# Norm factors ahead of the scatter on GpSimd, and row maxima split by upper halves

## The edit

On GpSimd, in a step's list, `norm_factor2` of a row moves from behind the select of head 0 to the end of the step before, behind `add_bias`; the first `scatter` moves from behind the select of head 2 to behind `norm_factors` in slot 3. On ScalarE, `normalise2` moves from slot 2 to slot 1, ahead of the copies `nmaxT_copy` and `oT_copy`, which stand at the head of slot 2. On VectorE the row maxima are reduced straight into part 0 of an fp32 tile with three parts; the parts are no longer cast to bf16, but the transpose and the subtractions read the upper 16 bits of each fp32 word. Two copies and two semaphores fall away with that, and `first_rest` now stands behind the last of the parts.

```diff
@@ -127,10 +127,7 @@
         Q = sb("Q", [128, 4, HEADS, T], BF16)
         K = sb("K", [128, 4, HEADS, T], BF16)
         V = sb("V", [128, 4, 2, HEADS, 32])
-        nmax3 = sb("nmax3", [128, 2, HEADS, 3])
-        nmax = sb("nmax", [128, 2, HEADS])
-        nmax_rest = sb("nmax_rest", [128, 2, HEADS])
-        nmax_parts = sb("nmax_parts", [128, 2, 2, PARTS, HEADS], BF16)
+        nmax = sb("nmax", [128, 2, 3, PARTS, HEADS])
         nmaxT = sb("nmaxT", [PARTS * HEADS, 2, T], BF16)
         P = sb("P", [128, HEADS, TRI])
         oT = sb("oT", [128, 2, T])
@@ -204,7 +201,7 @@
         third_out = [sem(f"third_out{n}") for n in range(2)]
         stack_in = [sem(f"stack_in{n}") for n in range(2)]
         nat_ps, max_sb = sem("nat_ps"), sem("max_sb")
-        nm_sb, nmp1, nmr1, nmp2, nmp3 = (sem(n) for n in ("nm_sb", "nmp1", "nmr1", "nmp2", "nmp3"))
+        nm_sb, nmp2, nmp3 = (sem(n) for n in ("nm_sb", "nmp2", "nmp3"))
         nmT_ps, nmT_sb = sem("nmT_ps"), sem("nmT_sb")
         max_in = [sem(f"max_in{n}") for n in range(2)]
         trn_ps, exp_sb, sel_sb, av_ps = sem("trn_ps"), sem("exp_sb"), sem("sel_sb"), sem("av_ps")
@@ -277,6 +274,10 @@
 
             return parts[:, c, 2 - n:4 + n:1 + 2 * n, :]
 
+        def upper(a):
+
+            return a.bitcast(BF16)[..., 1::2]
+
         def bass_diag(a):
 
             return bass.AP(a.tensor, a.offset, [list(a.ap[0]), [T, 2], [1, HALF]])
@@ -529,20 +530,22 @@
                                      oob_is_err=False).then_inc(scattered[b.r % 4], 16)
 
             def step(i):
-                b, r, q = i.lag(4), i.lag(6), i.lag(7)
+                b, u, q = i.lag(4), i.lag(5), i.lag(7)
                 for hd in range(HEADS):
                     if b.live():
                         keep_causal(b, hd)
-                    if hd == 0 and r.live():
-                        norm_factor2(r)
-                    if hd == 2 and q.live():
-                        scatter(q, 0)
-                    if hd == 3 and i.live():
-                        norm_factors(i)
+                    if hd == 3:
+                        if i.live():
+                            norm_factors(i)
+                        if q.live():
+                            scatter(q, 0)
                     if hd == 5 and q.live():
                         scatter(q, 1)
-                    if hd == 7 and i.live():
-                        add_bias(i)
+                    if hd == 7:
+                        if i.live():
+                            add_bias(i)
+                        if u.live():
+                            norm_factor2(u)
 
             pipeline(pool, step)
 
@@ -670,7 +673,7 @@
                         exp_scores(b, hd)
                     if hd == 0 and i.lag(1).live():
                         second_parts(i.lag(1))
-                    if hd == 2 and r.live():
+                    if hd == 1 and r.live():
                         normalise2(r)
                     if hd == 6:
                         if i.live():
@@ -739,33 +742,29 @@
             def row_max(b, hd):
 
                 wait(dve, nat_ps, b, per=HEADS, upto=hd + 1)
-                v.tensor_reduce(nmax3[0:HALF, b.r % 2, hd, :],
+                if hd == 0:
+                    wait(dve, nmT_ps, b.lag(2))
+                v.tensor_reduce(nmax[0:HALF, b.r % 2, :, 0, hd],
                                 ps[0:HALF, NAT + hd % 2, 0:TRI].rearrange("p (c s) -> p c s", c=3),
                                 AX.X, ALU.max, negate=True).then_inc(max_sb, 1)
 
 
-            def negate_max(b):
+            def second_max(b):
                 c = b.r % 2
                 wait(dve, max_sb, b, per=HEADS)
-                v.tensor_copy(nmax[0:HALF, 0, :], nmax3[0:HALF, c, :, 0])
-                v.tensor_tensor(nmax[0:HALF, 1, :], nmax3[0:HALF, c, :, 1], nmax3[0:HALF, c, :, 2], ALU.min).then_inc(nm_sb, 1)
-
-            def max_part0(b):
+                v.tensor_tensor(nmax[0:HALF, c, 1, 0, :], nmax[0:HALF, c, 1, 0, :], nmax[0:HALF, c, 2, 0, :],
+                                ALU.min).then_inc(nm_sb, 1)
+
+            def max_part1(b):
+                c = b.r % 2
                 wait(dve, nm_sb, b)
-                wait(dve, nmT_ps, b.lag(2))
-                v.tensor_copy(nmax_parts[0:HALF, b.r % 2, :, 0, :], nmax[0:HALF]).then_inc(nmp1, 1)
-
-            def max_rest(b):
-                wait(dve, nmp1, b)
-                v.tensor_tensor(nmax_rest[0:HALF], nmax[0:HALF], nmax_parts[0:HALF, b.r % 2, :, 0, :], ALU.subtract).then_inc(nmr1, 1)
-
-            def max_part1(b):
-                wait(dve, nmr1, b)
-                v.tensor_copy(nmax_parts[0:HALF, b.r % 2, :, 1, :], nmax_rest[0:HALF]).then_inc(nmp2, 1)
+                v.tensor_tensor(nmax[0:HALF, c, 0:2, 1, :], nmax[0:HALF, c, 0:2, 0, :], upper(nmax[0:HALF, c, 0:2, 0, :]),
+                                ALU.subtract).then_inc(nmp2, 1)
 
             def max_part2(b):
+                c = b.r % 2
                 wait(dve, nmp2, b)
-                v.tensor_tensor(nmax_parts[0:HALF, b.r % 2, :, 2, :], nmax_rest[0:HALF], nmax_parts[0:HALF, b.r % 2, :, 1, :],
+                v.tensor_tensor(nmax[0:HALF, c, 0:2, 2, :], nmax[0:HALF, c, 0:2, 1, :], upper(nmax[0:HALF, c, 0:2, 1, :]),
                                 ALU.subtract).then_inc(nmp3, 1)
 
             def third_parts(b):
@@ -924,9 +923,8 @@
                     v.memset(K[ROWS:MROWS, 2 * i.n:2 * i.n + 2], 1.0).then_inc(s_fill, 1)
                 turn((row_max, n, 5), (hits, r), (record_id, r))
                 turn((first_hit, r), (row_max, n, 6), (one_expert, r), (exp_sum, r))
-                turn((residual, u), (row_max, n, 7), (residual_stats, u), (negate_max, n), (residual_moments, u), (max_part0, n),
-                     (record_gate, r), (max_rest, n), (first_rest, i), (max_part1, n))
-                turn((max_part2, n))
+                turn((residual, u), (row_max, n, 7), (residual_stats, u), (second_max, n), (residual_moments, u), (max_part1, n),
+                     (record_gate, r), (max_part2, n), (first_rest, i))
 
             pipeline(dve, step)
 
@@ -1098,7 +1096,7 @@
                 wait(pe, nmT_sb, b.lag(1))
                 for n in range(2):
                     last = tp(ps[0:PARTS * HEADS, MID, n * HALF // 2:(n + 1) * HALF // 2].bitcast(BF16),
-                              nmax_parts[0:HALF, b.r % 2, n].rearrange("p s h -> p (s h)"), ident_bf[0:HALF, 0:HALF])
+                              upper(nmax[0:HALF, b.r % 2, n].rearrange("p s h -> p (s h)")), ident_bf[0:HALF, 0:HALF])
                 last.then_inc(nmT_ps, 1)
 
             def heads_transpose(b):
```

## The program it belongs to

```python
win = x[:, idx, :].reshape(B, Tp, K * F)
h = jnp.einsum('btd,du->btu', win, W) + b
...
q, k, v = (qkv[:, :, 0], qkv[:, :, 1], qkv[:, :, 2])
attn = jnp.einsum('bthd,bshd->bhts', q, k) * scale
attn = jnp.where(causal[None, None], -jnp.inf, attn)
attn = jax.nn.softmax(attn, axis=-1)
...
h = h + attn(layernorm(h))        # attn norms its input again and adds it back
G, idx = max(softmax(logits)), argmax(softmax(logits))
h = h + G * expert[idx](layernorm(h))
```

## Where the time went without the edit

| what | value |
|---|---|
| median of 3 runs | 606.0 us (605.38 to 606.32) |
| profiled execution, its own time | 606.83 us |
| its span in the trace | 605.1 us |
| mean granted clock of TensorE | 0.918 of full speed |
| busy, share of the span | PE 80%, PEld 66%, DVE 73%, ACT 59%, POOL 65% |
| first stage, 120 to 440 us | granted clock 1.00, TensorE busy 286.1 of 320 us |
| chain that ended last, by engine | POOL 23%, issue 23%, PE 20%, DVE 12%, ACT 7%, DMA 7% |

### One profiled run, no edit

The page is one execution under the profiler, slowest core; times in us unless marked ns, Lnnn a source line. Parts: engine busy times, 40 slices in busy tenths (PEclk is TensorE's granted clock), DMA queues, the critical chain, the costliest instruction groups (busy, mean ns, idle before and its releaser), DMA issues.

```text
span 605.1 us, 17544 instructions
## 1 busy us (share of the span) xinstructions
PE 483.5 (80%) x4393; PEld 400.7 (66%) x4393; DVE 442.3 (73%) x1685; ACT 358.9 (59%) x910; POOL 392.3 (65%) x766
## 2 busy tenths in 40 slices
PE   5788899898898899899889889999787517877660
PEld 4576787777777777777777777777564315666550
DVE  4666788888878888888887888888885444756650
ACT  1434677677676677667777677777766205544430
POOL 3213557776777776777777776677767423777774
PEclk9687999999999999999999999999999657877885
DMA  2333553533344433333344433333320035555530
GB/s 79 87 111 92 149 161 116 145 115 109 108 136 122 119 116 104 112 112 109 107 114 126 127 114 112 104 103 105 106 88 28 27 105 158 165 146 152 154 96 19
DMA packets 67456, 67.44 MB, mean 111 GB/s; under 512 B 35139, under 2 KB 58447, under 8 KB 67410
## 3 DMA queue, kind: packets, MB, share of 16 engines
q1 hardware_dynamic: 60498, 53.92, 32.0%
q0 software_dynamic: 6336, 12.47, 6.3%
q10 hardware_dynamic: 576, 0.53, 0.3%
HBM read 40.46 MB, written 26.48 MB: 111 GB/s over the span
## 4 chain that ended last, share of the span: by engine, by line
POOL 23%; issue 23%; PE 20%; DVE 12%; ACT 7%; DMA 7%; DVEq 2%; POOLq 2%; SPq 2%; ACTq 0%
PE ps L1039 6%; POOL rstd L492 5%; POOL rstd L514 4%; POOL P L477 4%; DMA out_dram<-y,tile_in 3%; ACT P L568 3%; PE ps L1019 3%; DVE z L806 2%; PE ps L1029 2%; DVEq L303 2%; PE ps L1127 2%; POOL base L502 2%; ACT qk L588 2%; POOL out_dram L553 2%; POOL bins L527 1%
## 5 line engine op out<-in xcount | busy, mean ns | idle before, releaser
L477 POOL TENSOR_SCALAR_AFFINE_SELECT P<-P 126x252 f32<-126x252 f32 x256 | 113.0, 453 | 80.8 <-ACT P L568 79.1
L742 DVE TENSOR_REDUCE nmax<-ps 126x3 f32<-126x378 f32 x256 | 137.7, 541 | 14.1 <-PE ps L1063 11.9
L568 ACT ACTIVATE P<-ps 126x378 f32<-126x378 f32 x256 | 121.0, 485 | 37.3 <-PE ps L1075 35.8
L553 POOL DMA_INDIRECT out_dram<-y,tile_in x70 | 69.9, 999 | 35.6 <-DVE y L982 18.0
L527 POOL DMA_INDIRECT bins<-rec,slot x64 | 69.3, 1082 | 29.9 <-issue 18.4
L1019 PE MATMUL ps<-tok_w_sb,xT 128*126 128x128 f32 x640 | 86.2, 285 | 1.4 <-DMA tok_b_sb<-in_L_tok_b_dram 1.4
L1019 PEld LDWEIGHTS ps<-tok_w_sb,xT 128*126 128x126 f32 x640 | 81.4, 202 | 2.0 <-DMA tok_b_sb<-in_L_tok_b_dram 1.8
L1073 PE MATMUL ps<-Q,K 99*126 99x252 bf16 x256 | 74.1, 290 | 0.6 <-ACT P L568 0.6
L1063 PE MATMUL ps<-causal,ident_bf 126*126 126x252 bf16 x256 | 70.5, 275 | 0.0
L1061 PE MATMUL ps<-K,Q 96*126 96x252 bf16 x256 | 70.3, 275 | 0.0
L1059 PE MATMUL ps<-K,Q 96*126 96x126 bf16 x256 | 58.2, 227 | 3.1 <-DMA K<-splits 1.6
(11 more groups left out here) (167 smaller groups left out, 1278.5 us busy)
## 6 DMA issues: line engine op xcount, KB each, us to landing
splits<-parts SPq DMA_DIRECT2D x96, 126.0 KB, 2.3
Q<-splits SPq DMA_DIRECT2D x96, 126.0 KB
K<-splits SPq DMA_DIRECT2D x96, 126.0 KB
tile_in<-bins SPq DMA_DIRECT2D x70, 129.0 KB, 2.1
xt<-in_x_dram SPq DMA_DIRECT2D x32, 128.0 KB, 2.5
out_dram<-y,tile_in POOLq DMA_INDIRECT x70, 2.2
experts<-in_L_ffn_W_dram SPq DMA_DIRECT2D x2, 512.0 KB
bins<-rec,slot POOLq DMA_INDIRECT x64, 3.3
```

Of the source, the lines that this page charges most:

```text
L477: g.affine_select(out=diag, in_=diag, compare_op=ALU.is_ge, fill=0.0, base=0, pattern=[[0, 2], [1, HALF]], channel_multiplier=-1).then_inc ...
L553: g.indirect_dma_start(out.rearrange("b t u -> (b t) u"), bass.IndirectOffsetOnAxis(ap=tile_in[:, t.r % RING, IDCOL:REC].bitcast(I32), axi ...
L568: a.activation(P[0:HALF, hd, :], ps[0:HALF, TRN + hd % 2, 0:TRI], ACT.Exp).then_inc(exp_sb, 1)
L742: v.tensor_reduce(nmax3[0:HALF, b.r % 2, hd, :], ps[0:HALF, NAT + hd % 2, 0:TRI].rearrange("p (c s) -> p c s", c=3), AX.X, ALU.max, negate ...
```

## Forecast, written ahead of the run

TensorE is busiest, but a ring run mostly by GpSimd orders each 13.5 us step. The scatter's gain and ScalarE's delay sum to 0 to 0.3 us more a step, about 3 us in all: 609 us, range 590 to 621.

## On the chip

New time over old: 1.0219, so slower.

The changed kernel takes 619.17 us (median of 4 runs, 617.0 to 620.17) against 605.69 us for the kernel before in the same series: 13.5 us more, ratio 1.0219 with a 95% interval of 1.0188 to 1.0251. That of before ran 606.83 us, 1.1 us above its median, so the two spans lie closer together than the medians.

The account below looks back on a forecast made before the run.

Parts of the forecast that it names:

- the scatter leaves the ring: On GpSimd, the first scatter (0.53 idle, 1.08 busy) moves behind the first factors: about 1.6 us a step, 50 over 32 rows.
- the ring: 13.5 us step's chain: head-7 exponential, select, bias, second factors, selects, scatter, head-3 select, first factors, z, q, k; mostly GpSimd.
- ScalarE stands from 339.6 to 341.4 us: ScalarE waits at the moved normalise2 for the second factors; 1.43 us of work formerly done during that wait comes afterwards.
- the select of head 3 starts no earlier than before: ScalarE is occupied until 344.2 to 344.6, so this select and the first factors start no earlier than 344.18.
- TensorE waits on for the copy of V: ScalarE's copy of V comes about 0.8 us later; TensorE, already waiting 0.76 us for it, waits longer.
- takes some of it up where it waits for z: Some 0.4 us of TensorE's longer wait for V is absorbed at its later wait for z.
- Sum: 0 to 0.3 us more a step, about 3 us in all: Net of all terms for the whole kernel, forecast at 609 us; chance of slower 0.50.
- the strongest way to a faster time: GpSimd's head-7 select and bias, undisturbed by casts, 0.4 us shorter each; factors 0.7 us sooner: 585 us; chance of faster 0.36.
- VectorE's saving is off the ring but for 0.1 us: About 0.7 us a row saved in small VectorE instructions, of which only 0.1 us counts on the ring.

## Review

### Why the prediction was right, and where its size was off

The forecast was 609 us in a range of 590 to 621, slower with a chance of 0.50; the kernel took 619.2 us against 605.7. The direction and the mechanism of a full step held, though the direction was called at even odds only; the size, 3 us instead of 13.5, did not, and the time lies 2 us inside the upper end of the range.

**The main cause.** normalise2 on ScalarE was moved ahead of two copies and the exponential of head 2, to a place where its factors are not ready. ScalarE works through its list in order, so everything behind it waits: in front of normalise2 it stood 65.1 us in the whole run, against 10.4 in the kernel before. With normalise2 alone put back the changed kernel takes 578.5 us, 27 us less than the kernel before: the move costs 40.7 us, the rest of the change gains 27.2, and 13.5 us of loss are left. With normalise2 alone moved, the kernel before takes 663.1 us. The Trainium skill, in "PSUM — Partial Sum Buffer", section "Engine vs sequencer instructions", states that ScalarE's, VectorE's and GpSimd's queues are strict FIFO (first in, first out); the trace agrees, as the copy of oT (the attention values' transposes read it), whose values TensorE had written at 342.6 us, started at 344.70, behind normalise2.

**Forecast: the scatter leaves the ring, about 1.6 us a step if nothing else held, and fits where GpSimd idles.** The ring is the closed chain of waits that sets the time of a step. The scatter did leave it: the idle time before the select of head 7 fell from 2.10 to 0.53 us in one step of each trace. With GpSimd's order alone changed a step takes 12.82 us instead of 13.70, so 0.9 us of the 1.6 is there to be had. With the row maxima changed as well it takes 12.75, and there TensorE is busy 95% of the time, which leaves little more. That 1.6 was too much does not show in the forecast's sum, since normalise2 in its new place ate the gain whole.

**Forecast: ScalarE stands from 339.6 to 341.4 us, and the select of head 3 starts no earlier than before.** Forecast wait 1.8 us, measured 1.97. Counted from the start of the bias, the select of head 3 began 5.41 us later before (338.77 to 344.18) and 5.53 us later after (327.13 to 332.66): the gain of the scatter was eaten whole, as foreseen.

**Forecast: TensorE waits on for the copy of V, and takes some of it up where it waits for z.** That TensorE waits longer was right; the instruction was another one, ahead of it. The transposes of oT, which stand before those of the normed records in TensorE's list, took the wait (1.2 to 39.0 us in the whole run), and the waits for z and for the normed records gave back 27.5 us.

**Forecast: "Sum: 0 to 0.3 us more a step, about 3 us in all". This is the step that failed.** A full step costs 0.18 us more (13.70 to 13.88), inside the forecast, 4.6 us over 25 steps, of which about 1.6 us fell in one step whose start ran at a lower clock (0.53 for 3.5 us). What was left out are the seven steps that empty the pipeline, from the last first factors to the last scatter. They cost 6.0 us more in the two traces (64.9 to 70.9 us), more than the 25 full steps together. In them no first factors are computed any more, so the ring, as read from the trace, is another: residual, its moments, second factors, normalise2, and then, because of the move, the copy of oT, its transposes, the records' transposes, the output projection and the next residual. ScalarE in two of these steps after the change:

```profile
474.61 0.88 ACT L641 ACTIVATE rec<-rec,neg_mz,rstd 126x128 f32<-126x128 f32 x2 [1.45 <-POOL neg_mz L517]
475.39 0.56 ACT L616 COPY oT<-ps 128x504 f32<-128x504 f32 x1
...
484.99 0.88 ACT L641 ACTIVATE rec<-rec,neg_mz,rstd 126x128 f32<-126x128 f32 x2 [2.74 <-POOL neg_mz L517]
485.77 0.56 ACT L616 COPY oT<-ps 128x504 f32<-128x504 f32 x1
```

and in the kernel before, where the copy of oT runs ahead of it:

```profile
464.26 0.58 ACT L613 COPY oT<-ps 128x504 f32<-128x504 f32 x1 [0.32 <-PE ps L1089]
464.74 0.49 ACT L568 ACTIVATE P<-ps 126x378 f32<-126x378 f32 x1
465.43 0.88 ACT L638 ACTIVATE rec<-rec,neg_mz,rstd 126x128 f32<-126x128 f32 x2 [0.20 <-POOL neg_mz L516]
```

That the place of normalise2 is what lengthens these steps is shown by two pairs of kernels that differ in nothing else, with one trace of each: moving it forward took the end of the pipeline from 64.9 to 71.0 us in the kernel before, and putting it back took it from 70.9 to 61.9 us in the changed kernel. The remaining difference, 13.5 us by the medians against 10.1 by the two spans, lies in which executions were profiled: the one after ran 2.2 us below its median, the one before 1.1 us above.

**Forecast, as the strongest way to a faster time: GpSimd's select of head 7 and its bias 0.4 us shorter each without the casts.** It did not come: they took 0.81 and 0.72 us after, as before.

**Forecast: VectorE's saving is off the ring but for 0.1 us.** In the kernel before it was: the row maxima alone change the time by a ratio of 0.9987 (0.9964 to 1.0010). The saving itself was larger than the 0.7 us a row of the forecast: VectorE's busy time fell by 33.7 us, 1.05 us a row. With normalise2 in its old place and the scatter off the ring the new row maxima are worth 8.5 us (586.97 to 578.46). Which wait they shorten there is not shown; by the two traces, which lie 5.3 us apart, 1.9 us fall in the 25 full steps and 1.8 in the steps that empty the pipeline.

### What to carry to other kernels

On an engine that works in order, an instruction that is put earlier in the list than its operand comes does not run earlier; it makes everything behind it late. Before moving one, look at what it waits for and at what runs during that wait: here 1.4 us of copies and exponential filled it for nothing, and one line turned a gain of 27 us into a loss of 13. Test the parts of a change apart, and count the steps that fill and empty a pipeline by themselves, since another ring may bind there.

### What the runs showed of the hardware that was not expected

The move of the second factors on GpSimd shifted which of its instructions meets VectorE, and left the sum as it was. Before, the power of the second factors took 1.18 us (340.35 to 341.53) beside VectorE's subtraction of two tensors in SBUF (L774, 340.27 to 340.95), and neg_m 0.19. After, neg_m takes 0.70 us, the power 0.72:

```profile
341.59 0.67 DVE L773 TENSOR_TENSOR parts<-rest,parts 128x504 bf16<-128x504 f32 x1
```

This subtraction runs from 341.59 to 342.26, and neg_m, two elements a partition, from 341.61 to 342.31. The Trainium skill, in "SBUF — State Buffer", section "SBUF: two separate sides", states that a VectorE instruction with two SBUF inputs and a GpSimd instruction that reads SBUF lock each other out for a whole instruction; the trace agrees, since neg_m ends 0.05 us after the subtraction and takes 0.19 us where none stands beside it. Whole, the second factors took 1.97 us before (339.83 to 341.80) and 2.02 after (341.61 to 343.63).

In the steps that empty the pipeline TensorE's granted clock is below full, a mean of 0.84 in the kernel before (427 to 492 us) and 0.80 after (432 to 503 us), with TensorE busy 44.0 of 65 and 47.3 of 71 us there; in the full steps, where it is busy 179.9 and 178.8 of 200 us, it is 1.00 and 0.99 (200 to 400 us). With normalise2 alone moved in the kernel before, the end ran at 0.79 and TensorE was busy 47.2 us. So part of the 6.0 us lost at the end is the same matmuls at a lower clock; how much of the 3.3 us more of busy time lies on the chain that ends last is not shown.
